# A turn's operations in a new order, and a patch embedding of rounded parts and rests

### Which function is being tuned?

```python
h = tok(x)                                  # einsum('bpd,ed->bpe', patches, W) + b, class token, + pos_embed
h = concatenate([h, txt], axis=1)           # 32 x 274 x 192
h = h + attn(layernorm(h))                  # 12 heads of 16, rope, causal softmax, float32
h = h + ffn(layernorm(h))                   # two routers of 4 experts each (192 -> 768 -> 192);
                                            # the second expert only for tokens over the first one's capacity
```

### What was edited?

It does two things. The embedding's weights and pixels are split into a rounded part (`F32R`, written by ScalarE) and the rest (pixels by GpSimd, weights by VectorE once), and each product of `embed` becomes three products with `F32R` operands. And the pieces of a turn stand in another order: on TensorE, `E0` comes after `UT1`, `UTt` and `KQt`, `UTt` comes up from behind `ATt`, and `S1` goes between `UT0` and `UT1`; on VectorE, `E0`, the `UTt` division, the tail's statistics and half of the expert choice move; on GpSimd the tail's root moves up.

```diff
-STEADY = [..., ("QK0", 1), ("E0", 0), ("V1", 1), ("QK1", 1), ("UT0", 4), ("UT1", 4),
-          ("KQt0", "1"), ("KQt1", "1"), ("E1", 0), ("AT", 4), ("XTt", "0"), ("ATt", "8"), ("UTt", "7"), ("PV0", 3),
+STEADY = [..., ("QK0", 1), ("V1", 1), ("QK1", 1), ("UT0", 4), ("UT1", 4), ("UTt", "7"),
+          ("KQt0", "1"), ("KQt1", "1"), ("E0", 0), ("E1", 0), ("AT", 4), ("XTt", "0"), ("ATt", "8"), ("PV0", 3),
...
-        w_emb = sb("w_emb", [P, EC, D])
+        w_emb = sb("w_emb", [P, EC, 2, D], F32R)
+        xh = sb("xh", [P, EC, NPATCH + 1], F32R)
+        xl = sb("xl", [P, EC, NPATCH + 1], F32R)
+        w_raw = PT[0][:]...[:, 0:EC * D]...
...
sync:
-                    sp.wait_ge(g_emptied[bank("E1", t.t - 1)], nth("E1", t.t - 1))
+                    sp.wait_ge(xl_set, t.t)
                     load_x(t.t + 1)
...
tensor:
             def embed(b, k):
                 if k == 0:
-                    pe.wait_ge(x_in[b % 2], 16 * (b // 2 + 1))
+                    if b == 0:
+                        pe.wait_ge(emb_low, 1)
+                    pe.wait_ge(xl_set, b + 1)
...
                 for c in range(EC):
-                    mm = pe.matmul(g[0:m, 0:D], xT[b % 2][:, c, cols], w_emb[:, c, :], start=(c == 0), stop=(c == EC - 1))
+                    products = ((xh, 0), (xh, 1), (xl, 0))
+                    for n, (x, part_of_w) in enumerate(products):
+                        mm = pe.matmul(g[0:m, 0:D], x[:, c, cols], w_emb[:, c, part_of_w, :],
+                                       start=(c == 0 and n == 0), stop=(c == EC - 1 and n == 2))
...
-                if t.new is not None:
-                    embed(t.new, 0)
                 if t.pre is not None:
                     project("V1", t.pre, xnT, w_qkv, 1, slice(2 * D, 3 * D + NE))
-                if t.at is not None:
-                    scores(t.at, 1)
-                if t.pre is not None:
                     project("QK1", t.pre, xnT, w_qkv, 1, slice(0, 2 * D))
                 if t.fin is not None:
...
                     turn_values("UT0", t.fin, Usb[t.fin % 2], tok(0))
+                if t.at is not None:
+                    scores(t.at, 1)
+                if t.fin is not None:
                     turn_values("UT1", t.fin, Usb[t.fin % 2], tok(1))
+                if t.tail[7] is not None:
+                    pe.wait_ge(usbt_copied, 4 * t.tail[7] + 4)
+                    turn_values("UTt", t.tail[7], UsbT, slice(0, P))
                 if t.tail[1] is not None:
...
                     turn_heads("KQt1", g, rrt, 1, range(4, 6))
+                if t.new is not None:
+                    embed(t.new, 0)
...
-                if t.tail[7] is not None:
-                    pe.wait_ge(usbt_copied, 4 * t.tail[7] + 4)
-                    turn_values("UTt", t.tail[7], UsbT, slice(0, P))
                 if t.mid is not None:
                     maxs_tail(t.mid)
...
scalar:
+            def round_pixels(b):
+                act.wait_ge(x_in[b % 2], 16 * (b // 2 + 1))
+                if b:
+                    act.wait_ge(g_filled[bank("E1", b - 1)], nth("E1", b - 1))
+                act.activation(xh[:], xT[b % 2][:], ACT.Copy).then_inc(xh_set, 1)
+            act.wait_ge(first_in, 16 * len(first))
+            act.activation(w_emb[:, :, 0, :], w_raw, ACT.Copy).then_inc(emb_high, 1)
+            round_pixels(0)
...
                     copy_heads(t.pre, 2)
+                if t.t + 1 < B:
+                    round_pixels(t.t + 1)
...
gpsimd:
+            def rest_of_pixels(b):
+                pool.wait_ge(xh_set, b + 1)
+                if b:
+                    pool.wait_ge(g_filled[bank("E1", b - 1)], nth("E1", b - 1))
+                pool.tensor_tensor(xl[:], xT[b % 2][:], xh[:], ALU.subtract).then_inc(xl_set, 1)
...
                 send(t.t, 1)
+                if t.t % 4 == 3 and (t.t + 1) // 4 < NG:
+                    root(LN1T, (t.t + 1) // 4, 1)
+                    spread_tail((t.t + 1) // 4)
...
                     causal(t.at, 2)
+                if t.t + 1 < B:
+                    rest_of_pixels(t.t + 1)
...
-                if t.t % 4 == 3 and (t.t + 1) // 4 < NG:
-                    root(LN1T, (t.t + 1) // 4, 1)
-                    spread_tail((t.t + 1) // 4)
...
vector:
+            dve.wait_ge(emb_high, 1)
+            dve.tensor_tensor(w_emb[:, :, 1, :], w_raw, w_emb[:, :, 0, :], ALU.subtract).then_inc(emb_low, 1)
...
+                g = (t.t + 1) // 4
+                if t.t % 4 == 3 and g < NG:
+                    aggr(LN1T, 1, norm_tail(g))
+                if t.tail[11] is not None and not t.hurried:
+                    divide_choices(t.tail[11])
                 if t.pre is not None:
...
                     rotate("QK0", ...)
                 if t.mid is not None:
                     reduce_max(t.mid, 1)
-                if t.new is not None:
-                    ... (take("E0", b), add base into h)
                 if t.pre is not None:
                     rotate("QK1", ...)
                 if t.fin is not None:
                     ... (divide UT0, UT1)
+                if t.tail[7] is not None:
+                    ... (divide UTt)
+                if t.new is not None:
+                    ... (take("E0", b), add base into h)
                 if t.mid is not None:
                     reduce_max(t.mid, 2)
...
-                if t.tail[7] is not None:
-                    ... (divide UTt)
                 if t.tail[10] is not None:
                     soften(t.tail[10])
                 if t.tail[11] is not None:
-                    choose(t.tail[11])
+                    if t.hurried:
+                        divide_choices(t.tail[11])
+                    mark(t.tail[11])
```

More of the change, by code:

```diff
@@ L61 @@
 CWIDTH = sum(CONSTS.values())
-STEADY = [("PV1", 4), ("PV2", 4), ("X", 1), ("V0", 1), ("QK0", 1), ("E0", 0), ("V1", 1), ("QK1", 1), ("UT0", 4), ("UT1", 4),
-          ("KQt0", "1"), ("KQt1", "1"), ("E1", 0), ("AT", 4), ("XTt", "0"), ("ATt", "8"), ("UTt", "7"), ("PV0", 3),
+STEADY = [("PV1", 4), ("PV2", 4), ("X", 1), ("V0", 1), ("QK0", 1), ("V1", 1), ("QK1", 1), ("UT0", 4), ("UT1", 4), ("UTt", "7"),
+          ("KQt0", "1"), ("KQt1", "1"), ("E0", 0), ("E1", 0), ("AT", 4), ("XTt", "0"), ("ATt", "8"), ("PV0", 3),
           ("QKt", "0"), ("KQ0", 1), ("KQ1", 1), ("RK", "12"), ("MT", 2), ("Vt", "0"), ("KQ2", 1), ("WO", 4), ("WOt", "8")]
@@ L320, in attention @@
         posf = sb("posf9", [P, UNIT])
+        w_raw = PT[0][:].rearrange("p h c -> p (h c)")[:, 0:EC * D].rearrange("p (c d) -> p c d", d=D)
         R = ps("round_banks", [P, 4, 512])
@@ L329, in attention @@
         x_in = sems("x_in", 2)
+        emb_high, emb_low = sem("emb_high"), sem("emb_low")
+        xh_set, xl_set = sem("xh_set"), sem("xl_set")
         txt_in = sems("txt_in", 4)
@@ L357, in attention @@
         stage_set, pad_set = sem("stage_set"), sem("pad_set")
-        first = ((w_emb, "w_emb"), (base, "base"), (biasb, "biasb"), (ident, "ident"))
+        first = ((w_raw, "w_emb"), (base, "base"), (biasb, "biasb"), (ident, "ident"))
         loads = ((w_qkv, "w_qkv"), (cosw, "cosw"), (sinw, "sinw"), (masks, "masks"), (tmask_f, "tmask"), (w_r, "w_r"))
@@ L413, in _ @@
                     for dst, src in first:
-                        sp.dma_start(dst[:], A[src]).then_inc(first_in, 16)
+                        sp.dma_start(dst if src == "w_emb" else dst[:], A[src]).then_inc(first_in, 16)
                     load_txt(0)
@@ L864, in _ @@
                     copy_heads(t.pre, 2)
+                if t.t + 1 < B:
+                    round_pixels(t.t + 1)
         @block.gpsimd
         def _(pool):
+            def rest_of_pixels(b):
[3 more added lines that the diff above has]
+                pool.tensor_tensor(xl[:], xT[b % 2][:], xh[:], ALU.subtract).then_inc(xl_set, 1)
             for x in (rr, rrt, nm, *ht, *QKT):
                 pool.memset(x[:], 0.0).then_inc(zeroed, 1)
+            rest_of_pixels(0)
             pool.memset(stage[:], 0.0).then_inc(stage_set, 1)
@@ L1112, in soften, with divide_choices @@
                 dve.tensor_tensor(z[:], lg, per_choice(mx[:]), ALU.subtract).then_inc(z_ready, 1)
-            def choose(u):
-                pmax, OH = K.pmax[:, cols(u), :], K.OH
+            def divide_choices(u):
+                pmax = K.pmax[:, cols(u), :]
                 dve.wait_ge(e_ready, u + 1)
@@ L1121, in choose, with mark @@
                 then(dve.tensor_reduce(pmax, ez[:], AX.X, ALU.max))
+            def mark(u):
+                pmax, OH = K.pmax[:, cols(u), :], K.OH
                 then(dve.tensor_tensor(z[:], ez[:], per_choice(pmax), ALU.is_equal))
@@ L1245, in _ @@
                         divide(f"UT{k}", b, k, att[:, k, :])
+                if t.tail[7] is not None:
+                    if t.tail[7]:
+                        dve.wait_ge(g_filled[bank("ATt", t.tail[7] - 1)], nth("ATt", t.tail[7] - 1))
+                    divide("UTt", t.tail[7], 2, attt[:])
+                if t.new is not None:
+                    b = t.new
```

(9 more changed lines are left out.)

### What did one profiled run look like?

How to read it: one execution, slowest core, us unless ns; L and a number is a source line. 1 busy time by engine, 2 the same in 40 slices (tenths; PEclk the granted TensorE clock), 3 DMA queues, 4 the chain that set the end, 5 groups by cost and what they waited for, 6 DMA issues and landing times. The chain is left out here.

```text
span 1287.9 us, 32465 instructions
## 1 busy us (share of the span) xinstructions
PE 1170.2 (91%) x12302; PEld 999.5 (78%) x12302; DVE 854.1 (66%) x1932; ACT 574.6 (45%) x1055; POOL 638.6 (50%) x1094
## 2 busy tenths in 40 slices
PE   5889999999999999999999998854999999999993
PEld 3667777778777877777787876644999999999993
DVE  5556767777776777777776777645997755554441
ACT  1134444444443444444543544333445555555540
POOL 4133334344653554553563454352633777764575
PEclk8899999999998999999998999776999999999997
DMA  6011121122321422322332221248776888977651
GB/s 204 21 42 37 48 72 48 49 61 83 114 64 60 128 78 60 115 98 59 103 112 59 81 94 55 64 153 331 247 259 228 242 258 271 290 236 255 222 186 32
DMA packets 84509, 168.01 MB, mean 130 GB/s; under 512 B 16590, under 2 KB 57845, under 8 KB 84352
## 3 DMA queue, kind: packets, MB, share of 16 engines
q1 hardware_dynamic: 70688, 139.90, 34.3%
q0 software_dynamic: 13664, 26.00, 5.6%
HBM read 123.85 MB, written 45.45 MB: 131 GB/s over the span
## 5 line engine op out<-in xcount | busy, mean ns | idle before, releaser
L1834 ACT ACTIVATE Gl<-h_ps,W 128x256 f32<-128x256 f32 x264 | 116.3, 474 | 174.0 <-PE h_ps L1744 165.9
L789 ACT ACTIVATE PT<-round_banks 128x1752 f32<-128x1752 f32 x96 | 156.6, 1631 | 77.6 <-PE round_banks L621 77.0
L926 POOL TENSOR_SCALAR_AFFINE_SELECT PT<-PT 128x512 f32<-128x512 f32 x192 | 117.8, 640 | 138.9 <-ACT PT L789 138.3
L1755 PE MATMUL y_ps<-W,Gl 128*128 128x192 f32 x1056 | 182.9, 328 | 0.0
L1755 PEld LDWEIGHTS y_ps<-W,Gl 128*128 128x128 f32 x1056 | 172.9, 191 | 0.0
L1744 PE MATMUL h_ps<-XH,Wh 128*128 128x256 f32 x528 | 149.1, 299 | 6.7 <-DVE Wl L1901 2.7
L523 PE MATMUL gen<-w_emb,xT 128*128 128x192 f32 (+1 forms) x768 | 145.5, 341 | 7.5 <-DMA ident<-in_ident_dram 7.5
L1744 PE MATMUL h_ps<-XH,Wl 128*128 128x256 f32 x528 | 141.8, 289 | 0.0
L523 PEld LDWEIGHTS gen<-w_emb,xT 128*128 128x128 f32 (+1 forms) x768 | 118.5, 172 | 22.8 <-DMA ident<-in_ident_dram 7.5
L621 PEld LDWEIGHTS round_banks<-QKT 32*128 32x128 f32 x2304 | 96.8, 190 | 43.9 <-issue 28.4
L621 PE MATMUL round_banks<-QKT 32*128 32x146 f32 (+2 forms) x2304 | 111.2, 321 | 20.6 <-DVE nm L1050 16.4
(11 more groups left out here) (281 smaller groups left out, 2412.0 us busy)
## 6 DMA issues: line engine op xcount, KB each, us to landing
W<-in_experts_dram SPq DMA_DIRECT2D x44, 771.0 KB, 5.4
W<-in_experts_dram SPq DMA_DIRECT2D x44, 672.0 KB
xT<-in_xT_dram SPq DMA_DIRECT2D x32, 591.0 KB, 4.7
X<-sorted_d SPq DMA_DIRECT2D x35, 386.0 KB, 5.8
stage<-rows_d SPq DMA_DIRECT2D x64, 192.0 KB
rows_d<-h SPq DMA_DIRECT2D x32, 192.0 KB, 4.0
out_dram<-h SPq DMA_DIRECT2D x32, 192.0 KB, 6.6
rows_d<-xn SPq DMA_DIRECT2D x32, 192.0 KB, 2.0
```

The costliest lines, as they stand in the source:

```text
L789: act.activation(PT[(JG * b + j) % 2][:], R[:, :, 0:438], ACT.Exp, scale=SCALE).then_inc(exps, 1)
L926: pool.affine_select(x[:, :, at:at + P], x[:, :, at:at + P], [[0, GH], [1, P]], ALU.is_ge, 0.0, base=0, channel_multiplier=-1)
L1755: mm = pe.matmul(y_ps[t.par][:, k * D:(k + 1) * D], Gl[t.par][:, f, k * P:(k + 1) * P], W[t.i][:, W2O + f * D:W2O + (f + 1) * D], start=(f ...
L1834: act.activation(Gl[t.par][:, f, :], h_ps[f % 3][:, 0:ROWS], ACT.Gelu, bias=W[t.i][:, B1O + f:B1O + f + 1]).then_inc(g_ready, 1)
```

### How fast was the old version?

| | before |
|---|---|
| time, median of 3 runs | 1292.92 us (1290.67 to 1293.93) |
| profiled execution: its time, its span | 1290.01 us, 1287.9 us |
| granted TensorE clock, mean | 0.949 |
| busy: PE, DVE, ACT, POOL | 1170.2, 854.1, 574.6, 638.6 us |
| PE busy from 500 to 600 us of the span | 96.71 us of 100, at clock 1.00 |
| PE busy from 800 to 900 us | 60.28 us of 100, at clock 0.71 |

### What was predicted before the run?

TensorE was taken as the limit in attention, busy 96.7 of 100 us at clock 1.00. From 1293 us, 25 less for the embedding, 9 less for the order and 3 more at the start gave about 1262, shaded to 1264 us, range 1243 to 1292.

### Did it help?

New time over old: 0.9625, so faster.

| | before | after |
|---|---|---|
| time, median of 4 runs | 1293.43 us (1290.67 to 1295.65) | 1244.48 us (1241.20 to 1249.20) |
| ratio after / before | | 0.9625, 95% interval 0.9586 to 0.9665 |
| profiled execution: its time, its span | 1290.01, 1287.9 us | 1241.20, 1239.3 us |
| busy: PE, DVE, ACT, POOL | 1170.2, 854.1, 574.6, 638.6 us | 1145.1, 858.9, 607.8, 726.8 us |
| four turns of the steady stretch, in sum | 98.53 us | 93.86 us |

The account below looks back on a forecast made before the run.

Parts of the forecast that it names:

- The two large terms of the sum: Attention turns: the embedding's saving, 25 us, and the order's, some 9 us, both taken from 1293 us.
- The embedding saves 25 us: Half embeddings: eighteen rounded products at 0.092 us, 1.66 us instead of 2.05, save 0.39 us a half over 64 halves.
- the bound by the weight load: Half embedding: if the weight load sets the 0.12 us, eighteen products take 2.1 us and the gain is nothing.
- The order gives a third to a half of 24 us: TensorE's idle time before scores and the tail's transpose, 24 us over 800 us: some 9 us counted on.
- still has the same work: VectorE, busy 75 of 100 us, keeps its work, so only a third to a half of 24 us is counted.
- The larger one: TensorE's idle time before scores that wait for VectorE's maxima: 3.8 of 6.6 us in 200 us.
- The smaller one: TensorE's idle time before the transpose behind the tail's division: 2.2 of 6.6 us in 200 us.
- the 24 us of idle time that the prediction had counted: TensorE's waits for VectorE's maxima and the tail's division: together 24 us over 800 us.
- GpSimd's rest: Pixels' rest on GpSimd: about 3.1 us for a turn's 1182 pixels, should not reach TensorE.
- ScalarE's rounding: Added work on ScalarE: 1.1 us a turn, from 1.63 us for 1752 columns; should not reach TensorE.
- the 3 us that were forecast: Kernel start: rounding, the rest and the weights' rest come before the first product, plus 3 us, once.
- The strongest way to a slower kernel: Embedding: 192-column rounded products at float32 rate, 0.34 us each; a half takes 6.2 us, time near 1550; slower 0.18.

### Why was the prediction right in direction and short in size?

The kernel became 3.75% faster (1293.4 to 1244.5 us) where 2.2% were forecast (1264 us, range 1243 to 1292). The main cause is the new order: with it alone, and the embedding in float32, the kernel took 1251.7 us, 0.9654 of the time of before (0.9615 to 0.9692). The rounded embedding alone, in the old order, came to 0.9961 (0.9920 to 1.0003), and four of its turns took 98.53 us, as before. The two large terms of the sum were thus the wrong way round. That the time fell inside the range, 1.5 us above its lower end, is in part luck: the embedding was put at 25 us and gave about 7, the order was put at 9 and gave about 36 over 30 turns, and the two errors have opposite signs.

**"The embedding saves 25 us", 0.39 us in each of 64 halves.** This step failed. The forecast took 0.12 us for an expert product with 256 columns and subtracted 64 columns. In the half with 128 patches stationary a product takes 0.112 us, and it still does with 128 columns in place of 192: the stationary side sets it, so the half went from 2.04 us to 2.16, a loss. In the half with 69 patches a product takes 0.087 us, and with 128 columns 0.064: there the columns count, and the half went from 2.00 to 1.65 us. The prediction named the bound by the weight load, but as all or nothing for both halves, and rested its sum on the other side. The Trainium skill, "TensorE: Matmul & The Clock Gate", section "LDWEIGHTS (loading the stationary operand)", has the load take its columns divided by 1.2, in ns. An estimate by it is 107 ns for 128 patches and 58 ns for 69. The trace agrees: 112 ns for 128 at either width, and with 69 a pace of 64 to 87 ns that is above 58 and moves with the width.

**What of that saving reaches the turn.** The forecast credited all 64 halves in full, as TensorE was busy 97 of 100 us. In the old order, with the new embedding alone, the sum of four turns stayed at 98.53 us. In one turn of the four the tail's maxima waited 0.37 us behind the shortened half for VectorE, which was still emptying the PSUM banks that they need; in another a wait for VectorE grew from 0.17 to 0.42 us. In the new order 0.24 us a turn came through, some 7 us over the program, which is all that the two halves save together (0.35 less 0.12, by the halves up to the start of the next piece).

**"The order gives a third to a half of 24 us", 9 us.** This step failed most. It read the waits as a lack of room on VectorE ("still has the same work"). The larger one, 1.92 us of TensorE once in four turns, was no lack of room: just before it VectorE had itself stood idle for 2.14 us, for one root of 0.57 us from GpSimd, which had first to mask scores. That is latency in a chain, and asking for the root earlier takes all of it away. With only the tail's statistics and their root put back to the end of the turn, VectorE idled 2.46 us again and every fourth turn went from 24.51 to 26.49 us. The smaller one, 1.07 us, was a matter of order on a busy engine: the division of UTt (the tail's attention values) stood behind maxima and layer statistics, though TensorE needed its bank. With only UTt put back, its turn went from 22.55 to 23.64 us. Seven times 1.98 and seven or eight times 1.09 us are about 22 us, nearly the whole of the 24 us of idle time that the prediction had counted.

**The clock was no term at all.** The prediction took the turns at clock 1.00, since the 100 us that it read were at 1.00. In the profile of before, TensorE's wait for the maxima came seven times, once with 1.4 us and then with 1.9. Two of the seven were followed by 10 us at clock 0.50, and each of these cost 4.9 us. The changed kernel has no such stretch in these turns. The Trainium skill, "TensorE: Matmul & The Clock Gate", Part 1, says that "the default state is throttled, and activity releases the throttle"; the trace agrees in that both falls, at 388 and 688 us, come right behind 1.9 us of idle time, and the clock came back to 1.00 while TensorE was busy without a gap. But five of the seven waits were followed by no fall, and what sets the two apart is not shown.

The account of the two profiles, over 30 turns, counted between starts of the transpose of the negated maxima (MT), from the second to the last (742.8 us before, 707.1 with the order alone, 700.0 after): 14 us for the tail's statistics, 7 to 8 for UTt, 10 for the clock, 7 for the embedding; 4 us of other moves in the order were not taken apart. Start and end are outside: the second MT comes 2.4 us later, behind 14 us at half clock (66 to 80 us) in place of 3, and the part behind the last one is 8.1 us shorter, though nothing is changed in the experts. That part took 458.4 us in the one profile of before, 450.3 after, 450.9 with the embedding alone, 453.6 with the order alone and 448.4 to 450.6 in the other three kernels. Either part of the change came with a shorter end, and neither was shown to cause it; these 8 us stay open.

**What was right.** GpSimd's rest took 2.71 us (3.1 forecast) and ScalarE's rounding 1.19 (1.1), and after the start TensorE waited for neither. At the start the first product comes 6.15 us later (13.68 instead of 7.53 us), twice the 3 us that were forecast, yet the first MT came at 62.5 instead of 63.8 us. The strongest way to a slower kernel, 192 rounded columns at the float32 rate of 0.34 us a product, did not come: they took 0.087 and 0.112 us.

### What carries over to other kernels?

Where the main engine waits 1 to 2 us on an engine that is busy only 75% of the time, look at what that engine itself waited for just before: if it idled for an answer from a third engine, ask earlier. Here that removed the whole wait and added no work. If it was busy, see whether what it did first was needed later than what the main engine waited for; then the order alone can be changed. Sum such waits together with the stretches at half clock that follow them, over the whole stage and not over one window. A faster matmul is worth little where the next piece waits for PSUM that another engine is still emptying; price it by the two pieces around it, and by the size of its stationary side as well as its moving one.

### What did the runs show of the hardware?

- A rounded float32 product was one instruction, where a float32 product was two (0.34 us with 192 moving columns). With 192 moving and 69 stationary columns it took 0.087 us, and 0.064 with 128 moving. With 128 stationary columns it took 0.112 us, for 192 and for 128 moving columns alike, and 0.119 us for 256 in the experts.
- Waits of 1.4 to 1.9 us in a stream that is otherwise 99% busy were followed by half clock in some turns and not in others: two of seven before, two of seven with the embedding alone, three of seven with the tail's statistics put back, none behind the waits of 1.1 us in the kernel with UTt put back. These stretches cost 3.3 to 9.2 us each.
- Two kernels with such waits spread widely in time: 1266 to 1289 us over four runs with the statistics put back and 1282 to 1305 us over ten with the embedding alone. The changed kernel ran from 1241 to 1249 us. But the kernel before, with the same waits, spread by 9 us over 13 runs, and the order alone, without them, by 9 us over four, so the waits alone do not explain the spread. Over 13 runs of the kernel before, the mean granted clock and the time moved together, from 0.949 at 1289.2 us to 0.940 at 1298.6.
